# Second attention: the output's normalisation pass on GpSimd instead of VectorE

**Profiler page.** How to read it: one execution, slowest core, us unless ns; L and a number is a source line. 1 busy time by engine, 2 the same in 40 slices (tenths; PEclk the granted TensorE clock), 3 DMA queues, 4 the chain that set the end, 5 groups by cost and what they waited for, 6 DMA issues and landing times.

```text
span 1105.0 us, 21065 instructions
## 1 busy us (share of the span) xinstructions
PE 1033.4 (94%) x6538; PEld 878.6 (80%) x6538; DVE 939.7 (85%) x2538; ACT 697.5 (63%) x1848; POOL 467.2 (42%) x527
## 2 busy tenths in 40 slices
PE   7999999998899989787899999999999899999997
PEld 6877878886687756444799999999999878788886
DVE  6899998887776799888667899999988798888885
ACT  2767777674455889678877677777777523333333
POOL 2345454432000588544001366666565543333443
PEclk9999999999899999789899999999999999999999
DMA  9000000000224486699301411011100000000000
GB/s 286 6 1 2 1 1 1 1 2 7 117 115 152 170 280 239 220 349 347 108 1 53 125 51 48 1 49 49 49 1 1 1 11 19 19 19 19 19 19 29
DMA packets 49783, 82.67 MB, mean 75 GB/s; under 512 B 4359, under 2 KB 35423, under 8 KB 49695
## 3 DMA queue, kind: packets, MB, share of 16 engines
q1 hardware_dynamic: 48319, 80.78, 21.5%
q10 hardware_dynamic: 1376, 0.79, 0.3%
HBM read 45.66 MB, written 35.90 MB: 74 GB/s over the span
## 4 chain that ended last, share of the span: by engine, by line
PE 40%; DVE 7%; issue 2%; ACT 2%; POOL 1%; DMA 1%; DVEq 0%; POOLq 0%; ACTq 0%
PE m_ps L2490 12%; PE a_ps L1297 9%; PE a_ps L1367 9%; PE f_ps L2391 4%; PE a_ps L1316 3%; PE m_ps L2514 1%; DMA k_raw<-vw_scratch 1%; PE a_ps L1346 1%; DVE m_xl L2699 1%; PE m_ps L2538 1%; DVE a_sm L1500 0%; ACT f_oq L2373 0%; DVE a_PTl L1524 0%; DVE a_mx L1516 0%; DVE m_g L2686 0%
## 5 line engine op out<-in xcount | busy, mean ns | idle before, releaser
L1388 ACT ACTIVATE a_U<-a_ps,a_mx 128x80 f32<-128x80 f32 x512 | 125.0, 332 | 23.6 <-DVE a_mx L1516 20.6
L1459 POOL TENSOR_TENSOR a_xrs<-a_xve,mhalf 128x1 f32<-128x1 f32 x32 | 31.5, 985 | 150.0 <-DVE a_xve L1588 150.0
L2606 POOL TENSOR_TENSOR m_half<-m_half 128x512 f32<-128x512 f32 x32 | 41.1, 1283 | 117.1 <-ACT m_half L2566 117.1
L1466 POOL TENSOR_TENSOR a_U<-a_U,a_rc 128x1280 f32<-128x1280 f32 x32 | 74.6, 2333 | 35.5 <-DVE a_rc L1506 35.5
L2573 ACT ACTIVATE m_ex<-m_ls 128x8 f32<-128x8 f32 x32 | 6.7, 209 | 131.1 <-DVE m_ls L2662 131.1
L2490 PE MATMUL m_ps<-m_wh,m_xh 128*128 128x512 f32 x256 | 85.6, 415 | 0.0
L2490 PE MATMUL m_ps<-m_wh,m_xl 128*128 128x512 f32 x256 | 80.0, 393 | 0.0
L2490 PE MATMUL m_ps<-m_wl,m_xh 128*128 128x512 f32 x256 | 79.7, 392 | 0.0
L984 PEld LDWEIGHTS a_ps<-vals,a_PT 128*128 128x128 f32 x640 | 76.4, 192 | 2.0 <-issue 0.4
L1516 DVE TENSOR_REDUCE a_mx<-a_ps 128x4 f32<-128x320 f32 x128 | 60.0, 470 | 19.7 <-PE a_ps L1297 19.6
L1098 DVE TENSOR_SCALAR a_U<-a_ps 128x320 f32<-128x320 f32 x128 | 59.2, 483 | 20.5 <-PE a_ps L891 11.6
(11 more groups left out here) (272 smaller groups left out, 3310.7 us busy)
## 6 DMA issues: line engine op xcount, KB each, us to landing
up_scratch<-f_ub SPq DMA_DIRECT2D x24, 512.0 KB, 3.0
f_ul<-up_scratch SPq DMA_DIRECT2D x24, 512.0 KB, 5.6
key_scratch<-p_keys SPq DMA_DIRECT2D x8, 640.0 KB, 6.8
k_raw<-key_scratch SPq DMA_DIRECT2D x8, 640.0 KB, 5.3
k_raw<-vw_scratch SPq DMA_DIRECT2D x4, 1280.0 KB, 6.0
vw_scratch<-p_vw SPq DMA_DIRECT2D x15, 320.0 KB, 5.8
h_scratch<-f_hh SPq DMA_DIRECT2D x8, 512.0 KB, 2.7
h_scratch<-f_hl SPq DMA_DIRECT2D x8, 512.0 KB, 3.1
```

What stands on the lines that cost most here:

```text
L1388: last = act.activation(U[a.p][:, h * KP:(h + 1) * KP], bank(a, g)[:, (h % 4) * KP:(h % 4 + 1) * KP], ACT.Exp, bias=mx[a.p][:, h:h + 1])
L1466: pool.tensor_tensor(heads(U[a.p]), heads(U[a.p]), rc[a.p][:].unsqueeze(2).broadcast_to([P, H, KP]), ALU.mult).then_inc(s_N, 1)
```

**Old kernel.**

- median of three runs: 1113.15 us
- span of the profiled execution (first to last instruction; its own time is one of the three above): 1105.0 us
- mean granted TensorE clock: 0.975 of full speed
- busy: TensorE, VectorE, ScalarE, GpSimd: 94%, 85%, 63%, 42%

**Reference program.**

```python
def layer_norm(t, g, eps=1e-05):
    mean = jnp.mean(t, axis=-1, keepdims=True)
    var = jnp.mean((t - mean) ** 2, axis=-1, keepdims=True)
    return (t - mean) * jax.lax.rsqrt(var + eps) * g
...
out = jnp.einsum('bhij,bhjd->bhid', attn, v)
out = out.transpose(0, 2, 1, 3).reshape(b, -1, INNER)
out = out @ Wout
return layer_norm(out, g_out)
```

**Modification.** The pass that subtracts the mean and multiplies by the reciprocal root, over `yb` of tile t - 2, leaves VectorE's step and stands in GpSimd's step, ahead of the multiplication and the addition. VectorE's aggregation of the statistics of tile t - 1, which writes the slot of tile t - 3, now waits for the addition of tile t - 3.

```diff
 a = t + -2
 if a.ok():
+    pool.wait_ge(s_rs2, a.of(lambda n: n + 1))
+    pool.tensor_scalar(yb[a.p][:], yb[a.p][:], yag[:, a.p, 0:1], yrs[:, a.p:a.p + 1],
+                       ALU.subtract, ALU.mult).then_inc(s_h, 1)
     pool.wait_ge(s_h, a.of(lambda n: n + 1))
     pool.tensor_tensor(yb[a.p][:], yb[a.p][:], fold.gout[:], ALU.mult).then_inc(s_yg, 1)
...
-if done.ok():
-    dve.wait_ge(s_rs2, done.of(lambda n: n + 1))
-    dve.tensor_scalar(yb[done.p][:], yb[done.p][:], yag[:, done.p, 0:1], yrs[:, done.p:done.p + 1],
-                      ALU.subtract, ALU.mult).then_inc(s_h, 1)
 if old.ok():
+    if old.t0 >= 2:
+        dve.wait_ge(s_x1, old.of(lambda n: n - 1))
     dve.bn_aggr(yag[:, old.p, :], st2[:, old.p, :]).then_inc(s_ag2, 1)
```

More of the change, by code:

```diff
@@ L1562, in body @@
                                       ALU.subtract, ALU.mult).then_inc(s_xn, 1)
-                old, new, done = t + -1, t + 5, t + -2
+                old, new = t + -1, t + 5
                 if old.ok():
```

**After the run.** Run time went up by 1.7%.

The changed kernel took 1133.62 us, the median of four runs (1131.25 to 1134.99), against 1112.53 us for the kernel before beside it: a ratio of 1.0172 with a 95% interval of 1.0146 to 1.0199. It is slower by some 19 us, and outside the range of the forecast.

What follows compares the result with a forecast made beforehand. TensorE was taken to bound the second attention's steady steps. A delay of 1 to 1.5 us against about half of at most 2.6 us relief summed to nought within a microsecond: 1113 us, between 1109 and 1120.

Steps and rivals of the forecast that it cites:

- What bounds the stage: Second attention, steady steps: TensorE is the bound, busy all 61.00 us at full clock; a step is about 8.42 us.
- VectorE's relief: Steady steps: 32 passes leave VectorE, 0.33 us a step, some 10.5 us in all, only lengthening its wait for TensorE.
- Where the delay would enter: GpSimd's addition, awaited by ScalarE's copy before TensorE's next output: about 0.12 us later, costing 1 to 1.5 us in all.
- the price of the pass: GpSimd's moved pass over 256 columns: estimated 0.45 us, from scalar passes of 1.34 us for 1,024 columns.
- the stated worst case: GpSimd's pass costs 0.73 us like its multiplication; copy 0.40 us late, TensorE stands 0.3 us each step, 9 us slower: 1122.
- let GpSimd start 0.33 us earlier: Steady steps: GpSimd starts its chain about 0.33 us earlier because VectorE ends its step earlier.
- the slack of 0.1 us: ScalarE's copy ended 0.21 us before TensorE's first weight load for that bank; a semaphore costs some 0.1, leaving 0.1 us.
- The relief at the hand-over: Last attention steps and hand-over to experts: VectorE's relief in 8 steps gives at most 2.6 us, about half expected.

**Why the prediction was wrong.**

The forecast was 1113 us, nearly no change (1109 to 1120); the kernel took 1133.6, a ratio of 1.0172 to the kernel before.

**What bounds the stage was right.** The prediction said that TensorE fills the steady steps and that VectorE's relief would only lengthen its wait. With the pass on neither engine, everything else as changed, the kernel took 1117.7 us, a ratio of 1.0032 (1.001 to 1.0054): 32 passes less on VectorE bought nothing. The steady steps stayed at 8.4 us; the 3 to 4 us more lie behind the last output copy (217.9 us, where the kernel before with the new wait alone has 214.2), at the hand-over to the experts, where TensorE waited 3.75 us instead of 1.69 and the granted clock then was 0.50 for 6 us instead of 0.57 for 4.

**Where the delay would enter was right.** It named the loop of GpSimd's addition, ScalarE's copy into one of two buffers and TensorE's single output bank. A third buffer, with GpSimd's pass left at its full length, cut the time from 1133.6 to 1121.6 us, and the first and the last copy were again 264.0 us apart, against 281.3 in the changed kernel and 264.9 before.

**The step that failed is the price of the pass.** The forecast took 0.45 us for 256 columns, scaled from a pass of GpSimd over 1,024 columns that takes 1.34 us. It measured 1.22 us. The pass it was scaled from multiplies and adds; the moved one subtracts and multiplies. As multiply and add, with the same scalars from memory, the pass took 0.55 us; as subtract and multiply with constants it took 1.07. So the pair of operations was the error, and scalars from memory add only 0.15. Even the stated worst case, 0.73 us and 1122 us in all, took the price of another kind of pass. This is the main cause of the measured outcome: the pass at 1.22 us instead of the 0.45 assumed closed a loop that had 0.1 us to spare. It is not all of it: with the pass at 0.55 us the kernel still took 1123.3 us, a ratio of 1.0086 (1.0055 to 1.0116), above the range of the forecast. The pair of operations is thus 10 of the 21 us between the medians; of the rest, 5.9 us lie between the first and the last output copy (270.8 us against 264.9), where the terms below act.

**Two smaller terms were missing.** From start to start the pass adds 0.08 us more than it lasts. And the forecast let GpSimd start 0.33 us earlier, as VectorE has one pass less. But GpSimd's addition, later by then, fell on VectorE's `a_den`, an instruction on 16 columns with two inputs in SBUF: its mean from 660 to 840 us rose from 0.25 to 0.49 us, and its end stood 0.03 us behind the end of the addition. So 0.24 of the 0.33 us was given back. This agrees with the Trainium skill, SBUF — State Buffer, section "SBUF: two separate sides": GpSimd and VectorE share a pair of ports, held for a whole instruction, and a VectorE instruction with two SBUF inputs is blocked while GpSimd reads SBUF. The held instruction costs time only in the closed loop: with three buffers it took 0.54 us in the mean, and the steps stayed at 8.4.

**The sum with the measured terms.** The loop runs over two steps: VectorE's end of step, GpSimd's chain, the copy, TensorE's outputs and the next scores, then VectorE again. The pass adds 1.30 us of GpSimd's time from start to start (714.28 to 715.58), `a_den` 0.24, VectorE's missing pass takes off 0.33: 1.21 us in two steps, less about 0.1 of slack. Measured: 9.33 + 8.62 = 17.95 us against 16.83, so 1.12. The same sum for the multiply-and-add pass is 0.64 + 0.31 - 0.33 = 0.62, measured 2 x 8.66 - 16.83 = 0.49, and for the pass with constants 1.15 + 0.10 - 0.33 = 0.92, measured 17.65 - 16.83 = 0.82. The sums lie 0.09 to 0.13 us above what was measured, which agrees with the slack of 0.1 us that the prediction read from the trace. Its worst case charged the delay in every step; a loop that closes after two steps costs half of that in each: 0.56 us a step here, and over the stage 16.4 us.

**The relief at the hand-over didn't come either.** The prediction expected about 1.3 us back there. Instead TensorE's wait for VectorE's `m_xl` grew from 1.71 to 3.25 us: GpSimd's passes over the last two tiles stood ahead of its sums for the experts, for which VectorE then waited 2.96 us, and the last tile's passes ran beside VectorE's small instructions. In the profiled times this hardly shows: behind the last output copy lie 213.8 us, against 213.5 before and 214.2 with the new wait alone, so there was neither relief nor a loss to speak of. With three buffers and the pass of the last two tiles back on VectorE the kernel took 1116.9 us instead of 1121.6, and the wait was 1.76 us.

The new wait on VectorE has no part in the loss: alone in the kernel before it gave 1114.5 us, a ratio of 0.9998 (0.9979 to 1.0017). Between its profiled execution (a span of 1114.2 us) and the changed kernel's (1131.3) lie 17.1 us: 1.1 ahead of the first output copy, 16.4 between the first and the last, and 0.4 less behind them. What the medians differ by beyond that, 19 to 21 us in all, is not split further: before the stage the profiles scatter by up to 10 us, with the granted clock (0.90 between 250 and 300 us in the profile of the kernel before, 0.73 in the changed kernel's), and the 4.7 us between 1121.6 and 1116.9 us are 1.9 in their traces.

**What to carry to other kernels.**

Before work moves to an engine that looks idle, follow its result to the next buffer or bank that someone waits for: here GpSimd had 22 of 61 us free, but its result had 0.1 us of slack. Price the pass from a row with the same operations, not the same kind of instruction alone; where there is none, the dearest neighbour is no bound (the dearest pass of GpSimd over this tile took 0.73 us, the moved one 1.22), so time the operation itself first. A spare buffer separates lateness from load: here it gave back 12 us and left GpSimd's work as it was.

**What the runs showed of the hardware.**

- On GpSimd, over 128x256 fp32, subtract then multiply took 1.22 us with scalars from memory and 1.07 with constants, multiply then add 0.55 us with scalars from memory. VectorE did the first in 0.41. For a sum of two tensors of 2,048 columns, the Trainium skill, GPSIMD Engine Reference, section 3.1, puts GpSimd at 1.96 times VectorE's time; no run here has that size, and this pass came to 3.0 times.
- Small VectorE instructions beside GpSimd passes were held to two to five times their length: 0.24 to 0.63 us for one on 16 columns, 0.23 to 1.13 us for one on 8. One on 8 columns took 1.29 us in the kernel before too, beside a sum of GpSimd of 1.29 us. Taking work off VectorE can therefore slow it, by moving when GpSimd runs.
- The granted clock behind TensorE's wait at the hand-over did not go by the length of that wait. It was 0.63 for 4 us behind a wait of 3.27 us and 0.50, the lower level of 1.2 GHz, for 6 us behind 3.75 us; but it was 1.00 behind 3.25 us in the changed kernel. Behind 1.71 and 1.76 us it was 1.00, and behind 1.69 us, with only the wait on VectorE added, 0.57 for 4 us.
